# The second norm's estimate, inverse deviation and normalising, each moved earlier in its engine's queue

**Profile.** One profiled execution on the slowest core, in us unless ns is written; L12 is line 12 of the kernel. 1 busy time (PEld: TensorE's weight loads), 2 busy tenths in 40 slices (PEclk: granted clock), 3 DMA queues, 4 the chain that ended last, 5 costly groups with the idle time before them and its releaser, 6 DMA issues.

```text
span 1091.1 us, 21188 instructions
## 1 busy us (share of the span) xinstructions
PE 997.3 (91%) x6436; PEld 846.9 (78%) x6436; DVE 732.6 (67%) x2176; ACT 592.8 (54%) x1226; POOL 698.1 (64%) x785
## 2 busy tenths in 40 slices
PE   4699999999989998779989999999999999999990
PEld 3577778788777776558878898889888898889890
DVE  4678888887877887746654686565647665855634
ACT  1255566555575555546654656555656566655641
POOL 5556666666766565346765777676776767777543
PEclk8999999999999999889989999999999999999995
DMA  6344343433343333425674667566787666666746
GB/s 188 85 102 99 99 107 101 103 101 101 101 110 92 80 79 74 175 77 160 175 193 99 139 158 155 131 147 148 162 211 178 119 172 123 168 140 156 163 78 178
DMA packets 114998, 142.57 MB, mean 131 GB/s; under 512 B 15184, under 2 KB 88144, under 8 KB 114768
## 3 DMA queue, kind: packets, MB, share of 16 engines
q1 hardware_dynamic: 87600, 106.62, 34.4%
q0 software_dynamic: 24576, 33.57, 18.2%
q10 hardware_dynamic: 2720, 1.17, 0.5%
HBM read 90.71 MB, written 29.36 MB: 110 GB/s over the span
## 4 chain that ended last, share of the span: by engine, by line
PE 48%; DVE 2%; ACT 1%; POOL 1%; issue 1%; DMA 1%; DVEq 0%; POOLq 0%; SPq 0%; ACTq 0%
PE attn L1342 16%; PE gate_bank L1342 15%; PE value_bank L1342 15%; PE turn_bank L1352 2%; DMA acc_rows<-y,slots_now 1%; DMA last<-acc_rows 1%; PE attn L1430 0%; POOL acc_rows L1283 0%; POOL arena L1265 0%; DVE stats L1567 0%; DVE hidden L1560 0%; DVE last L1578 0%; DVE h_lo L1552 0%; ACT L1465 0%; ACT y L1479 0%
## 5 line engine op out<-in xcount | busy, mean ns | idle before, releaser
L1283 POOL DMA_INDIRECT acc_rows<-y,slots_now x128 | 201.7, 1576 | 127.3 <-ACT y L1479 98.2
L1560 DVE TENSOR_TENSOR hidden<-gate,value_bank 128x512 f32<-128x512 f32 x128 | 88.0, 688 | 196.7 <-ACT gate L1465 192.8
L787 ACT ACTIVATE probsT<-scoreT 128x356 f32<-128x356 f32 x256 | 117.7, 468 | 143.8 <-PE scoreT L618 119.5
L945 DVE CUSTOM_DVE_ANT_0 scored<-score,band 128x178 f32<-128x178 f32 x512 | 149.9, 337 | 62.0 <-PE score L589 57.9
L1465 ACT ACTIVATE gate<-gate_bank 128x512 f32<-128x512 f32 x128 | 76.7, 599 | 146.8 <-PE value_bank L1342 146.7
L1342 PE MATMUL attn<-w_hi,h_hi 128*128 128x256 f32 x512 | 147.4, 288 | 5.2 <-DVE weight_of L153 2.7
L1342 PE MATMUL attn<-w_hi,h_lo 128*128 128x256 f32 x512 | 143.7, 281 | 0.0
L1342 PE MATMUL attn<-w_lo,h_hi 128*128 128x256 f32 x512 | 143.7, 281 | 0.0
L589 PE MATMUL score<-k_stack,q_stack 96*128 96x178 f32 x512 | 123.4, 324 | 7.2 <-DVE nmax L945 4.4
L589 PEld LDWEIGHTS score<-k_stack,q_stack 96*128 96x128 f32 x512 | 88.7, 193 | 36.9 <-DVE nmax L945 16.8
L618 PE MATMUL scoreT<-q_stack,k_stack 97*128 97x356 f32 x256 | 116.7, 457 | 0.0
(11 more groups left out here) (213 smaller groups left out, 2422.1 us busy)
## 6 DMA issues: line engine op xcount, KB each, us to landing
arena<-in_w SPq DMA_DIRECT2D x96, 512.0 KB, 3.9
k_stack<-high_k SPq DMA_DIRECT2D x128, 64.0 KB, 2.2
q_stack<-high_q SPq DMA_DIRECT2D x128, 64.0 KB, 2.3
arena<-in_xT SPq DMA_DIRECT2D x16, 256.0 KB, 2.9
arena<-in_x SPq DMA_DIRECT2D x16, 256.0 KB, 3.1
arena<-in_cT SPq DMA_DIRECT2D x16, 256.0 KB, 3.7
k_stack<-low_k SPq DMA_DIRECT2D x64, 64.0 KB, 2.2
q_stack<-low_q SPq DMA_DIRECT2D x64, 64.0 KB, 2.2
```

Of the source, the lines that this page charges most:

```text
L787: nc.scalar.activation(probsT[g % 2][:, u % HG, :, :].rearrange("p a s -> p (a s)"), scoreT[u % 2][:, 0:2 * SPAN], ACT.Exp, scale=1.0 / DH ...
L945: op = nc.vector.tensor_tensor_reduce(scored[t % 2][:, q, :], score[t % 2][:, q * SPAN:(q + 1) * SPAN], band[:, q, :], -1.0, BIG, ALU.add, ...
L1283: nc.gpsimd.indirect_dma_start(dram["acc"][c], bass.IndirectOffsetOnAxis(ap=now[:, m:m + 1], axis=0), y[m][:], None, compute_op=ALU.add).t ...
L1560: nc.vector.tensor_tensor(hidden[f % 2][:], gate[f % 2][:], value_bank[f % 2][:], ALU.mult).then_inc(hidden_ready, 1)
```

**Timings so far.**

| | before |
|---|---|
| median of 3 runs | 1093.72 us (1092.81 to 1095.04) |
| the profiled execution | 1093.0 us, its span 1091.1 us |
| mean granted TensorE clock | 0.974 |
| TensorE busy | 997.3 us (91%) |
| VectorE busy | 732.6 us (67%) |
| ScalarE busy | 592.8 us (54%) |
| GpSimd busy | 698.1 us (64%) |

**Reference program.**

```python
x = _layernorm(x + _L0_attn_ref(x, A, B, W, b))                      # first norm, "Y"
# attention: q and k with rotary angles, 16 heads of 16, |i - j| <= 50
scores = jnp.where(dist <= WINDOW, q @ k / sqrt(16), -1e9)
out = softmax(scores) @ v
x = _layernorm(x + out @ Wo.T + bo)                                  # second norm, "O"
# experts: router logits = silu(x @ router_w1) @ router_w2, top 64 tokens of each expert, gated FFN, scatter-add
x = _layernorm(x + _L0_ffn_ref(x, router_w1, router_w2, w1, w2, w3))

def _layernorm(x, axis=-1, eps=1e-05):
    m = jnp.mean(x, axis=axis, keepdims=True)
    v = jnp.var(x, axis=axis, keepdims=True)
    return (x - m) / jnp.sqrt(v + eps)
```

**Patch.** The estimate on ScalarE stays in slot 9, but goes ahead of that slot's `keep_maxima` and `exponentials`. GpSimd's `inverse_deviation` of O goes ahead of `inverse_sums(it, -2)`. VectorE's normalising of O goes from slot 11 (behind that slot's maxima and odd additions) to slot 10 (behind that slot's maxima). The drain keeps its order.

```diff
-        NORMAL = {"O": (4, 7), "statistics": 8, "estimate": 9, "normalise": 11, "OX": 13, "x2T": 14, "R": 15, "r1": 15}
+        NORMAL = {"O": (4, 7), "statistics": 8, "estimate": 9, "normalise": 10, "OX": 13, "x2T": 14, "R": 15, "r1": 15}
...
                 drain = it.fixed and it.i >= NB
-                if drain and there(it, "O"):
+                if there(it, "O"):
                     inverse_deviation(it, "O")
                 if behind:
                     inverse_sums(it, -2)
-                if there(it, "O") and not drain:
-                    inverse_deviation(it, "O")
                 if there(it, "Y"):
                     inverse_deviation(it, "Y")
...
             def step(it):
                 for t in range(NH):
+                    if slot(it) is NORMAL and t == slot(it)["estimate"] and there(it, "O"):
+                        estimate(it, "O")
                     if t in (1, 5, 9, 13):
                         keep_maxima(it, t)
                     exponentials(it, t)
...
-                    if t == slot(it)["estimate"] and there(it, "O"):
+                    if slot(it) is DRAIN and t == slot(it)["estimate"] and there(it, "O"):
                         estimate(it, "O")
```

**Effect.** Slower: a run takes 0.93% more time than it did.

| | before | after |
|---|---|---|
| median | 1093.26 us (4 runs) | 1103.26 us (4 runs, 1102.47 to 1105.88) |
| ratio of the two | | 1.0093, interval 1.0072 to 1.0114 |
| span of the profiled execution | 1091.1 us | 1100.4 us |
| mean granted TensorE clock | 0.974 | 0.975 |
| TensorE busy | 997.3 us | 1002.8 us |

The kernel is slower by 10 us, at the same clock. The 16 batches overlap, so the clearest measure is the distance between the starts of one instruction in neighbouring batches. I take `pre_O`, the addition with which VectorE begins the second norm's statistics. From 101 us on these distances are 26.10, 26.08, 26.09 us before the change and 27.22, 27.16, 27.18 us after it.

The account below looks back on a forecast made before the run. The prediction took VectorE, without a gap in slots 9 to 15, and ScalarE's queue up to x2T as limits: 14 x 0.65 = 9 us lost, less perhaps 1 us, so 1093.7 + 8 = 1101.7 us, range 1091 to 1106 us.

Parts of the forecast that it names:

- TensorE's wait for x2cur becomes a wait for maxima: Transposes before slot 14's scores: about 1 us wait per batch goes, almost all becoming a wait for slot 12's maxima.
- The delay goes through sums, ScalarE's queue, x2T and the router's matmuls: Late shuffled sums hold ScalarE's queue up to copy x2T, so the router's matmuls start about 0.65 us later.
- The delay is 0.73 us, 0.65 us of it felt: VectorE's two normalising instructions make the shuffled sums 0.73 us later; the router's matmuls start about 0.65 us later.
- GpSimd's reordering has room: GpSimd's queue in the attention batch: its changed order was said to have room; no size given.
- 14 batches lose alike: Batches with the normal slots: 14 x 0.65 = 9 us lost.
- the sum of 8 us: Whole kernel: 9 us lost over 14 batches, less perhaps 1 us, added to 1093.7 us.
- The estimate's stall of ScalarE vanishes: Slot 9: the early estimate holds up the exponentials, which should vanish in the wait that goes; no size given.

**Why the prediction was right, and where its sizes were off.**

The main cause of the measured outcome, 1103.26 us instead of 1093.26: the normalising of the second norm, moved ahead of the odd additions on VectorE and stretched there by GpSimd's work beside it, delays the shuffled softmax sums by 1.13 us per batch; ScalarE waits for them in its queue, so the copy x2T and the router's matmuls behind it are 1.1 us late, and a batch takes 27.18 instead of 26.09 us. With the normalising alone put back the kernel took 1095.14 us; with only ScalarE's inverting of those sums moved behind the copy, it took 1093.01 us, at the same lateness on VectorE. That second edit leaves 0.40 of the 1.09 us per batch: the maxima of slot 12 stay 0.49 us late by the stretch, and TensorE waits for them too.

- **TensorE's wait for x2cur becomes a wait for maxima: right.** VectorE has no gap in slots 9 to 15, so another order of the same work can't bring the maxima of slot 12 forward. The wait (9.9 us in 10 batches) went, and the scores of slot 14 began no sooner, but 0.49 us later. In the kernel where GpSimd waits for the normalising and ScalarE inverts the sums behind the copy, x2cur was ready 1.5 us early, TensorE waited 0.42 us for maxima instead, and a batch took 26.10 us, as before the change. The size of the lead was wrong and didn't matter: the prediction had x2cur over 2 us sooner, it was ready 1.4 us sooner (6.11 us behind the start of the statistics instead of 7.54).
- **The delay goes through sums, ScalarE's queue, x2T and the router's matmuls: right.** The sums, the logarithm in ScalarE's queue, x2T and the router's matmuls are each later by 1.07 to 1.13 us behind the start of the statistics. Inverting the sums behind the copy gains 0.69 us per batch in the changed kernel and 0.07 us in the kernel before, where the sums came just in time.
- **The delay is 0.73 us, 0.65 us of it felt: this step failed in size.** It took the normalising at its old duration and said that GpSimd's reordering has room. GpSimd had room in its own queue, but the new order put its inverse sums beside the normalising, which then took 1.20 us. The sums came 1.13 us later: 0.64 us for which the normalising held VectorE's queue before, and 0.49 us of stretch. The batch lost 1.09 us, not 0.65. With GpSimd waiting until VectorE had normalised, the normalising took 0.73 us, a batch lost 0.63 us, and the kernel took 1097.28 us. The trace of the kernel before could have given the warning: there the normalising of the first norm, two instructions of the same kind and shape, runs beside GpSimd's inverse sums and takes 1.16 us (timeline of VectorE and GpSimd):

```profile
293.54 1.16 DVE L969 TENSOR_SCALAR x<-pre_Y,mv_Y,rstd_Y 128x256 f32<-128x256 f32 x2
...
293.69 0.86 POOL L486 TENSOR_TENSOR inverse<-inverse,rough 128x256 f32<-128x256 f32 x1
```

- **14 batches lose alike: wrong too, and it hid the first error.** Eight distances between batches lost 8.7 us together; the last six, during which the router's top-64 work runs as well, lost 1.7 us, in one trace each. The times agree with that: 14 times 1.09 us would be 15.3 us, and the interval of the ratio ends at 12.5 us. That the sum of 8 us came near the measured 10 us (9.3 us in the spans) is luck, as the two errors had opposite signs. Why the later batches lose so little stays open.
- **The estimate's stall of ScalarE vanishes: not contradicted, and not shown by itself.** With the estimate put back alone the kernel took 1102.39 us; but this also started the normalising 0.23 us later and stretched it by 0.16 us less, so two effects of nearly the same size are mixed in it. With the normalising back in its place instead, 0.2 us per batch remain of the early estimate and GpSimd's order (1095.14 us against 1092.87 before); which of the two wasn't separated.

The stretch has the shape that the Trainium skill describes in "SBUF — State Buffer", section "Who interferes with whom": VectorE's `tensor_scalar` can run in a mode that needs the port pair shared with GpSimd, and whichever instruction comes first holds the pair to its end. The traces agree on who is slowed. In the changed kernel the second normalising instruction starts at 297.33, together with a GpSimd multiplication that keeps its 0.72 us:

```profile
297.33 0.88 DVE L969 TENSOR_SCALAR x2cur<-pre_O,mv_O,rstd_O 128x256 f32<-128x256 f32 x1
```

The first of the two took 0.41 us, this one 0.88 us. In the kernel before, the normalising of the first norm starts at 293.54, ahead of the GpSimd multiplication at 293.69, and there that multiplication took 0.86 us. On the length of the hold the trace is less clear: the 0.88 us end 0.16 us behind the multiplication (298.05), and a whole 0.41 us of work behind it would have ended later. That removing the overlap removes the stretch is measured; that a shared port is the means is the page's statement.

**What to carry to other kernels.**

A wait on the busiest engine is worth removing only if what stands behind it in the same stretch comes sooner too: here VectorE had no gap, so the wait moved one place on. Moving an instruction forward in an in-order queue moves all that it passes back; look up who waits for those, and price them at the time for which the instruction holds the queue. Then look at what the other engines will be doing at its new time: a reordering on GpSimd that costs GpSimd nothing can stretch the VectorE instruction beside it by more than half (0.73 to 1.20 us here). Look for the same pair of instructions in the trace before: it may already show the stretch. And price a stretch by its place: with the first norm's normalising back from 1.16 to 0.73 us in the kernel before, a batch gained 0.07 us; with the second norm's back from 1.20 to 0.73 us in the changed kernel, 0.46 us, as the sums stood behind it.

**What the runs showed of the hardware that I had not expected.**

- A pair of VectorE `TENSOR_SCALAR` of 128x256 f32, SBUF to SBUF, takes 0.73 us with GpSimd idle and 1.20 us beside GpSimd's arithmetic on 128x256, in the same slot of the steady batches. GpSimd's multiplication that started with the second of the pair kept its 0.72 us. Beside GpSimd's instructions on 128x2 alone (the normalising put back to its old slot) the pair took 0.72 us.
- ScalarE's issue of the transfer of the maxima stands for 0.64 us in its queue, and the exponential behind it starts 0.84 us after the copy that the transfer reads, as here behind copy and issue of slot 13, in the kernel where GpSimd waits for the normalising and ScalarE inverts the sums behind the copy x2T (timeline of ScalarE):

```profile
293.11 0.26 ACT L798 CAST nmaxT<-attn 8x128 fp32r<-8x128 f32 x1
...
293.40 0.64 ACTq L804 DMA_DIRECT2D q_stack<-nmaxT  x1
...
294.21 0.47 ACT L787 ACTIVATE probsT<-scoreT 128x356 f32<-128x356 f32 x1 [0.84 <-ACT nmaxT L798]
```

A small copy of 0.26 us with a transfer behind it thus held the queue for 1.1 us here.
